# A vision tower layer on eight cores: image 0's patches requested together, tokenizer weights by another queue, new instruction orders

**Profiler page.** One profiled execution on the slowest core, in us unless ns is written; L12 is line 12 of the kernel. 1 busy time (PEld: TensorE's weight loads), 2 busy tenths in 40 slices (PEclk: granted clock), 3 DMA queues, 4 the chain that ended last, 5 costly groups with the idle time before them and its releaser, 6 DMA issues.

```text
span 411.3 us, 9093 instructions; the slowest of 8 cores (406.6 to 411.3 us)
## 1 busy us (share of the span) xinstructions
PE 351.3 (85%) x3000; PEld 213.9 (52%) x3000; DVE 299.8 (73%) x843; ACT 259.9 (63%) x573; POOL 302.8 (74%) x408
## 2 busy tenths in 40 slices
PE   5678977769786999999898999999998997878875
PEld 2554744334244765454567554545574564564644
DVE  0439969578887796989996786999889974545523
ACT  2353458777865778778646866886768868433140
POOL 4381577689989799998696879978889999470500
PEclk9999989999988999999999999999999999899999
DMA  7399110957682694757736721598587557900421
GB/s 181 91 268 288 39 41 2 209 91 135 108 130 53 117 130 78 103 105 122 124 67 151 128 46 35 102 130 140 93 159 129 109 96 134 131 12 0 59 77 44
DMA packets 138030, 43.78 MB, mean 106 GB/s; under 512 B 124444, under 2 KB 136448, under 8 KB 137984
## 3 DMA queue, kind: packets, MB, share of 16 engines
q1 hardware_dynamic: 137984, 43.21, 56.5%
HBM read 12.03 MB, written 1.81 MB: 34 GB/s over the span
## 4 chain that ended last, share of the span: by engine, by line
POOL 31%; PE 16%; DVE 14%; DMA 13%; issue 10%; SPq 8%; ACT 6%; DVEq 0%; POOLq 0%; ACTq 0%
POOL parts L2576 14%; DMA probsT<-parts 8%; POOL probs L2567 6%; DMA patches<-xt 4%; DVE probs L1904 3%; PE rest L561 2%; POOL patches_l L2518 2%; POOL sw L2591 2%; PE rest L563 2%; PE rest L562 2%; SPq L400 2%; POOL sw_hl L2598 2%; DMA identb_s<-identb 2%; DVE score L1873 2%; ACT parts L1359 1%
## 5 line engine op out<-in xcount | busy, mean ns | idle before, releaser
L2576 POOL TENSOR_TENSOR parts<-probs,parts 128x441 f16<-128x441 f32 x112 | 113.2, 1039 | 15.1 <-ACT parts L1359 14.1
L1349 ACT ACTIVATE probs<-probs,nmx 128x441 f32<-128x441 f32 x112 | 72.8, 653 | 12.8 <-DVE nmx L1904 12.6
L1359 ACT ACTIVATE parts<-probs 128x441 f16<-128x441 f32 x112 | 59.2, 569 | 31.7 <-DMA probsT<-parts 21.9
L2567 POOL TENSOR_SCALAR probs<-probs,rec 128x441 f32<-128x441 f32 x112 | 69.4, 638 | 11.7 <-DVE rec L1912 11.7
L1904 DVE CUSTOM_DVE_ANT_0 probs<-scores,mask 128x441 f32<-128x441 f32 x112 | 63.8, 612 | 15.0 <-POOL parts L2576 6.2
L2518 POOL TENSOR_TENSOR patches_l<-patches,patches_h 128x768 f16<-128x768 f32 x16 | 26.4, 1660 | 17.6 <-ACT patches_h L1275 17.6
L1873 DVE MATCH_REPLACE8 score<-top,score 128x441 f32<-128x441 f32 x64 | 38.0, 602 | 0.0
L1871 DVE MAX8 top<-score 128x8 f32<-128x441 f32 x64 | 36.2, 607 | 0.3
L561 PE MATMUL front<-wtok_h,patches_h 128*128 128x256 f16 x96 | 26.9, 280 | 6.7 <-POOL patches_l L2518 6.1
L561 PE MATMUL front<-zT_h,wqkv_h 128*128 128x441 f16 x64 | 22.5, 351 | 6.5 <-DVE q_l L1783 3.3
L562 PE MATMUL front<-wtok_l,patches_h 128*128 128x256 f16 x96 | 26.9, 280 | 0.0
(11 more groups left out here) (311 smaller groups left out, 1109.6 us busy)
## 6 DMA issues: line engine op xcount, KB each, us to landing
patches<-xt SPq DMA_DIRECT2D x12, 384.0 KB, 5.4
patches<-xt SPq DMA_DIRECT2D x8, 192.0 KB, 4.0
out<-h SPq DMA_DIRECT2D x3, 384.0 KB
probsT<-wqkv SPq DMA_DIRECT2D x1, 1024.0 KB, 8.5
probsT<-parts SPq DMA_TRANSPOSE x62, 4.2
probsT<-wqkv SPq DMA_DIRECT2D x1, 512.0 KB, 9.5
probsT<-wfx SPq DMA_DIRECT2D x1, 512.0 KB, 9.2
probsT<-wxT SPq DMA_DIRECT2D x1, 512.0 KB, 10.2
```

Source lines behind the costliest of these rows:

```text
L1349: A_(probs[probs_place(i, s)][:, j, :], probs[probs_place(i, s)][:, j, :], ACT.Exp, scale=-1.0, bias=nmx[:, n:n + 1], accum_out=den[:, n:n ...
L1359: A_(parts[s % 2][:, 0, j * NP:j * NP + TOKENS], probs[probs_place(i, s)][:, j, :], ACT.Copy).then_inc(part_high, 1)
L2567: G_.tensor_scalar(probs[probs_place(i, s)][:, j, :], probs[probs_place(i, s)][:, j, :], rec[:, n:n + 1], 1.0, ALU.mult, ALU.mult).then_in ...
L2576: G_.tensor_tensor(parts[s % 2][:, 1, own], probs[probs_place(i, s)][:, j, :], parts[s % 2][:, 0, own], ALU.subtract)\
```

**Starting point.**

| | us |
|---|---|
| median of 3 runs | 413.71 (413.26 to 415.9) |
| the profiled execution's own time | 413.74 |
| span in the profile, slowest core | 411.3 (the cores: 406.6 to 411.3) |
| TensorE (PE) busy | 351.3 (85% of the span) |
| VectorE (DVE) busy | 299.8 (73%) |
| ScalarE (ACT) busy | 259.9 (63%) |
| GpSimd (POOL) busy | 302.8 (74%) |
| largest line of the chain that ended last | GpSimd's low part of the probabilities, 14% of the span |
| second largest | the transposing DMA of those parts, 8% |

**Computes.**

```python
h = patches @ W.T + b                                   # 441 x 768 by 768 x 256
x = layernorm(h)
d2 = x2[:, :, None] + x2[:, None, :] - 2.0 * einsum('bnc,bmc->bnm', x, x)
adj = top_k(-(d2 + big * eye), 32)                      # the 32 nearest
q, k, v = split(x @ Wqkv, 3)                            # 8 heads of 64
attn = softmax(where(adj, q @ k.T * SCALE, -inf))
h = h + (attn @ v) @ Wout + bout
x = layernorm(h)
fx_mid, x_mid = x @ W_fx + b_fx, x @ W_x + b_x
slice_weights = softmax((x_mid @ W_slice + b_slice) / temp)
slice_token = einsum('bhnc,bhng->bhgc', fx_mid, slice_weights) / (slice_norm + 1e-5)
attn = softmax(einsum('bhgc,bhkc->bhgk', slice_token @ W_q, slice_token @ W_k) * SCALE)
out_x = einsum('bhgc,bhng->bhnc', attn @ (slice_token @ W_v), slice_weights)
h = h + out_x @ W_out + b_out
```

**Change tried.**

1. Image 0's third and fourth patch tiles get memory of their own (inside `score`, not yet in use), so that image 0's four tiles are asked for with no wait, and image 1's first two wait only for image 0's first two.
2. The two halves of the tokenizer weights are loaded by ScalarE's DMA queue, each with its own semaphore. ScalarE splits a half when it has come, and TensorE's first product starts on the first half. The waits for the remaining first constants move to where they are used.
3. The exponentials of the token attention are written to the second half of the "s2" PSUM bank instead of to SBUF, and that bank is freed one step later.
4. All five programs and both slot lists have a new order; the fillers (matmuls without use, `keep_warm`) are fewer at the start and more at the end.

```diff
+        wtok_in, early_in = [[sem(f"{x}{n}") for n in range(2)] for x in ("wtok_in", "early_in")]
...
+        early = [score[:, :, :].rearrange("p t n -> p (t n)")[:, n * KT * P:(n + 1) * KT * P]
+                 .rearrange("p (k n) -> p k n", k=KT) for n in range(2)]
+
+        def patches_of(i, t):
+
+            return early[t - 2] if i == 0 and t >= 2 else patches[t % 2][:]
+
+        def patches_arrived(i, t):
+
+            if i == 0:
+                return (early_in[t - 2], (16, 32)[t - 2]) if t >= 2 else (patches_in[t], 16)
+            n = 32 * i - 16 + (16, 32)[t // 2] if t % 2 == 0 else 48 * i - 32 + (16, 48)[t // 2]
+            return patches_in[t % 2], n
...
             def load(i, t):
 
-                if i * NT + t >= 2:
-                    sp.wait_ge(patch_low, i * NT + t - 1)
+                if i > 0:
+                    sp.wait_ge(patch_low, t + 1 if i == 1 and t < 2 else i * NT + t - 1)
                     take_wait()
...
             def load_first():
-                sp.dma_start(*first_consts[0]).then_inc(first_in, 16)
                 load(0, 0)
-                for t, dram in first_consts[1:]:
+                load(0, 1)
+                for t, dram in first_consts[2:]:
                     sp.dma_start(t, dram).then_inc(first_in, 16)
-                load(0, 1)
...
             load(2, 0)
+            load(2, 1)
             turn(0, 0)
-            load(2, 1)
-            load(2, 2)
             turn(0, 1)
...
+            def keep_warm_last(n):
+
+                pe.wait_ge(*front.gone(*FRONT_SLOTS[-2]))
+                take_wait()
+                keep_warm(n, front.bank(*FRONT_SLOTS[-2]))
+
             def tok(i, t):
-                if i == t == 0:
-                    pe.wait_ge(wtok_high, 2)
-                    keep_warm(3, front.bank("tok", 0, 0))
-                    pe.wait_ge(wtok_split, 2)
                 pe.wait_ge(patch_low, i * NT + t + 1)
                 bank_ = empty(front, "tok", i, t)
                 for k in range(KT):
+                    if i == t == k == 0:
+                        pe.wait_ge(wtok_high, 1)
+                        keep_warm(3, bank_)
+                    if i == t == 0 and k % (KT // 2) == 0:
+                        pe.wait_ge(wtok_split, 1 + k // (KT // 2))
...
+            for n in range(2):
+                act.dma_start(*first_consts[n]).then_inc(wtok_in[n], 16)
             A_(den[:, 0:1], width_s[:, 0:1], ACT.Exp, scale=0.0)
 
             def setup_tok(n):
-                act.wait_ge(first_in, 16 * len(first_consts))
+                act.wait_ge(wtok_in[n], 16)
...
             def token_exp(i):
-                act.wait_ge(*rest.gone("s2", i, 0))
+                act.wait_ge(attn_shifted, i + 1)
+                aexp = rest.bank("s2", i, 0)[:, PAIRS * SLICES:2 * PAIRS * SLICES].rearrange("p (c k) -> p c k", c=PAIRS)
                 A_(aexp, ash, ACT.Exp, scale=SCALE).then_inc(attn_exped, 1)
...
             setup_rest(1)
             setup_bias()
+            low_patches(1, 2)
+            setup_logits()
+            low_patches(1, 3)
             root1(1, 0)
+            scale_probs(0, 0)
             root1(1, 1)
-            scale_probs(0, 0)
```

More of the change, by code:

```diff
@@ L275, in build @@
         flat = attnT[:, :, :].rearrange("p a b -> p (a b)")
-        ash, aexp = [flat[:, n * 256:(n + 1) * 256].rearrange("p (c k) -> p c k", c=PAIRS) for n in range(2)]
+        ash = flat[:, 0:256].rearrange("p (c k) -> p c k", c=PAIRS)
         flat = probsT[:, :, :, :, :].rearrange("p a b c d -> p (a b c d)").bitcast(fp32)
@@ L589, in warm_up @@
             def warm_up():
-                for _ in range(4):
+                for _ in range(3):
                     mm(setup_banks[0][:, :], width_s[:], token[:, :, :], start=True, stop=True)
@@ L948, in _ @@
             tok(0, 3)
-            keep_warm_for(8, front, "tok", 1, 0)
+            keep_warm_for(4, front, "tok", 1, 0)
             tok(1, 0)
@@ L955, in _ @@
             gram(0, 1)
-            gram(0, 2)
             qk(0, "k", 0)
             qk(0, "k", 1)
-            keep_warm(6, score_banks[0])
             setup()
+            gram(0, 2)
+            tok(1, 1)
+            gram(0, 3)
             qk(0, "q", 0)
-            gram(0, 3)
             qk(0, "q", 1)
-            tok(1, 1)
+            qk(0, "q", 2)
+            scores(0, 0)
+            scores(0, 1)
             tok(1, 2)
             tok(1, 3)
-            scores(0, 0)
-            scores(0, 1)
+            scores(0, 2)
             vals(0, 0)
             vals(0, 1)
-            qk(0, "q", 2)
+            scores(0, 3)
             vals(0, 2)
+            keep_warm_for(7, rest, "pv", 0, 0)
+            vals(0, 3)
             qk(0, "k", 2)
-            scores(0, 2)
-            scores(0, 3)
-            vals(0, 3)
+            keep_warm_for(4, rest, "pv", 0, 0)
+            turn_z(1, 0)
             scores(0, 4)
-            qk(0, "k", 3)
[L979 to L985, removed]
+            scores(0, 5)
+            keep_warm_for(3, rest, "pv", 0, 0)
+            norms(1)
+            scores(0, 6)
+            turn_z(1, 1)
+            qk(0, "k", 3)
             gram(1, 0)
@@ L988, in _ @@
             scores(0, 7)
+            qk(0, "q", 3)
+            qk(1, "q", 0)
             scores(0, 8)
+            scores(0, 9)
+            pv(0, 0)
+            qk(1, "q", 1)
+            scores(0, 10)
+            scores(0, 11)
             qk(1, "k", 0)
             qk(1, "k", 1)
+            pv(0, 1)
+            scores(0, 12)
             gram(1, 2)
-            pv(0, 0)
             gram(1, 3)
[L995 to L1002, removed]
             scores(0, 13)
             qk(1, "q", 2)
+            scores(1, 0)
             qk(1, "q", 3)
+            scores(1, 1)
             qk(1, "k", 2)
-            scores(1, 0)
-            scores(1, 1)
             pv(0, 2)
+            scores(1, 2)
+            scores(1, 3)
             vals(1, 0)
-            scores(1, 2)
-            vals(1, 1)
-            scores(1, 3)
             pv(0, 3)
+            scores(1, 4)
+            scores(1, 5)
             proj(0, 0)
             proj(0, 1)
+            scores(1, 6)
             proj(0, 2)
+            proj(0, 3)
             tok(2, 0)
-            proj(0, 3)
-            scores(1, 4)
-            scores(1, 5)
             turn_z2(0, 0)
@@ L1046, in _ @@
             gram(2, 1)
+            fxs(0, 2)
             qk(2, "q", 0)
             qk(2, "q", 1)
+            scores(1, 9)
+            fxs(0, 3)
             pv(1, 0)
@@ L1081, in _ @@
             outputs(0, 2)
+            pv(1, 3)
+            scores(2, 3)
             outputs(0, 3)
-            pv(1, 3)
             vals(2, 1)
+            scores(2, 4)
+            scores(2, 5)
             proj(1, 0)
             proj(1, 1)
-            scores(2, 4)
-            scores(2, 5)
             proj(1, 2)
+            tok(3, 0)
             proj(1, 3)
-            tok(3, 0)
+            turn_z2(1, 0)
             tok(3, 1)
-            turn_z2(1, 0)
-            vals(2, 2)
-            vals(2, 3)
             logits(1, 0)
-            turn_z2(1, 1)
+            logits(1, 1)
             scores(2, 6)
             scores(2, 7)
-            logits(1, 1)
+            turn_z2(1, 1)
+            fxs(1, 0)
+            vals(2, 2)
             tok(3, 2)
+            tok(3, 3)
+            turn_z(3, 0)
+            logits(1, 2)
             scores(2, 8)
-            fxs(1, 0)
-            tok(3, 3)
-            logits(1, 2)
             scores(2, 9)
+            vals(2, 3)
             logits(1, 3)
+            turn_z(3, 1)
             fxs(1, 1)
-            turn_z(3, 0)
-            turn_z(3, 1)
             fxs(1, 2)
-            fxs(1, 3)
             norms(3)
@@ L1115, in _ @@
             gram(3, 1)
-            qk(3, "k", 0)
+            fxs(1, 3)
             pv(2, 0)
+            qk(3, "q", 0)
+            qk(3, "q", 1)
             scores(2, 10)
             scores(2, 11)
-            qk(3, "q", 0)
-            qk(3, "q", 1)
+            qk(3, "k", 0)
             tokens(1, 0)
             tokens(1, 1)
+            scores(2, 12)
+            scores(2, 13)
+            qk(3, "q", 2)
+            token_tr(1)
             qk(3, "k", 1)
+            token_q(1)
             qk(3, "k", 2)
-            token_tr(1)
-            scores(2, 12)
-            token_q(1)
-            scores(2, 13)
             token_scores(1)
@@ L1132, in _ @@
             gram(3, 2)
+            gram(3, 3)
+            attn_tr(1)
+            qk(3, "q", 3)
+            blend(1)
             scores(3, 0)
-            attn_tr(1)
-            qk(3, "q", 2)
-            blend(1)
-            gram(3, 3)
+            scores(3, 1)
             mixes(1, 0)
             mixes(1, 1)
-            qk(3, "q", 3)
-            scores(3, 1)
+            qk(3, "k", 3)
+            pv(2, 2)
             scores(3, 2)
-            pv(2, 2)
-            qk(3, "k", 3)
             outputs(1, 0)
@@ L1504, in _ @@
             high_parts(0, 5)
```

(277 more changed lines are left out.)

611 lines of the change are left out of this document (263 added, 348 removed), and 17 rows, old and new, of the table FRONT_SLOTS.

**After the run.** New time over old: 0.9609, so faster.

The changed kernel takes 398.83 us (median of 4, 397.48 to 398.94), the kernel before 414.8 us beside it (median of 4). The ratio is 0.9609, with a 95% interval of 0.9563 to 0.9655. Every median here is taken over the executions that no die spent at a lower granted clock; the few others took 3 to 7% longer. The profiled execution of the changed kernel took 398.94 us, with a span of 396.9 us on its slowest core, core 7.

What follows compares the result with a forecast made beforehand. The prediction saw image 0's late patch tiles and qkv weights holding up the start, with DMA first idle, then saturated, and no slack behind. It summed 413.7 - 6 - 0.5 - 1 to about 406.5 us, range 400 to 412.5 us.

Steps and rivals of the forecast that it cites:

- the term of the new orders: Rewritten call orders over the whole kernel: not priceable from the profile rows, put at 1 us gained, give or take 4.
- the term of the earlier loads: Start of the kernel: loads moved into the idle DMA stretch begin image 0's attention about 6 us earlier.
- the free DMA bandwidth between 10 and 20 us: Start: DMA engines only 0.35 busy at 85 GB/s; filling this was to save 6.5 to 7 us of the saturated stretch.
- up to 5.4 us: Start, ScalarE: image 0's fourth tile could be split this much earlier, the sum of its and its forerunner's waits.
- The transfer of 11.24 us: Image 1's second tile, said to land this slowly in the DMA crowd, on the chain to the first low part, 68.61 us.
- 1.8 to 2.25 MB: Start: data that would move earlier if the 10 us at 85 GB/s ran at 266 to 310 GB/s.
- an earlier start reaches the end, as nothing behind it has slack: After the start: no slack resets the pipeline, so nearly all of the roughly 6 us should reach the end.
- The exponentials in PSUM, set at 0 to 1 us with the fillers: Token attention's exponentials in PSUM and the tail's fillers: together 0 to 1 us gained, entered as 0.5 us.
- The route to a slower kernel: VectorE's and GpSimd's new orders cost 2 us in each of four images, about 417 us; slower by over 1%: chance 0.10.

**Why the prediction was wrong.**

The prediction had the direction right and the size wrong: 406.5 us forecast, 398.8 us measured, below the range. The step that failed is the term of the new orders, set at 1 us, give or take 4, where they measured 8.4 us alone; beside it the term of the earlier loads, set at 6 us by themselves, measured 0.8 us, within the noise.

**The main cause is the new order of the calls, which the prediction could not price and set at 1 us, give or take 4.** With the new orders alone, on the old loads, the kernel took 405.6 us, 8.4 us less than the 414.0 us of before. With the new orders kept only up to the end of image 0's attention, it took 409.5 us, so 10.7 of the 16 us come from the order of the calls behind that point. In image 2 TensorE had been idle 5.2 of 85.5 us and GpSimd 12.7 us, much of it waiting for VectorE's reciprocals; with the new order it was 1.3 and 5.3 us. When 4.3 us of matmuls without use were added there, image 2 grew by 3.3 us in the changed kernel and by 1.3 us in the kernel before: the gaps that had been there were gone. Which of the moved calls did this is not shown; call lists, slot lists and fillers were changed together. In image 1, 4.9 us of GpSimd's work on the logit weights had been moved into the start, where GpSimd waits anyway. With it put back alone the kernel took 403.1 us, 4.3 us more; moved, but with the old order behind it, image 1 was no more than 0.6 us shorter than before (81.2 for 81.8 us).

**The step "the earlier loads start image 0's attention 6 us earlier, and nearly all of it reaches the end" failed as it was argued.** With the new loads and the old orders the kernel took 413.2 us, a ratio of 0.9967 with an interval up to 1.0002. The first attention step was done 2.1 us earlier, not 6. The prediction took the free DMA bandwidth between 10 and 20 us for time won. But the tokenizer weights, now issued 3.2 us later (0.72 to 3.92 us for the first half) and sharing the DMA engines with four patch tiles, landed after 6.9 and 8.4 us instead of 3.2 and 5.4, the first tokenizer tile was finished 2.4 us later and the fourth at the same time; and the qkv weights, which did come earlier, were not touched before 29.7 us because of their place in ScalarE's list. The new order splits them at 22.0 us, and with it the same loads, with the exponentials in PSUM, are worth 6.7 us (405.6 to 398.8 us); with the new order and the old loads ScalarE stood still for 8.74 us ahead of that split. So the 6 us came out near the right size only together with the order, and by another way than the prediction gave, which is luck.

**Two rows were misread.** The prediction took ScalarE's splits at 19.39 and 22.17 us for image 0's third and fourth tile and added their two waits to "up to 5.4 us". They are image 0's fourth and image 1's first tile; counting the splits from the start would have shown it. The fourth tile's split came no earlier in the median of the cores (19.0 us both times). The transfer of 11.24 us is image 1's third tile, asked for at 30.00 us, and not the second, which was asked for at 28.88 us and landed at 40.13 us, as slowly. Two sums are off as well, by little: 1.8 to 2.25 MB at 266 and 310 GB/s are 6.8 to 7.3 us, not 6.5 to 7, and the terms add up to 406.2 us, not 406.5.

**That an earlier start reaches the end, as nothing behind it has slack, held with the new orders only.** There the loads make the start 5.8 us shorter, and at the end of the run the medians of the spans differ by 6.9 us. With the old orders the start was 2.1 us shorter, but image 0 then took 1.0 us and the tail 1.7 us more, and the medians of the spans are equal within 0.3 us.

**The exponentials in PSUM, set at 0 to 1 us with the fillers, gained nothing that shows.** With the old slot order they cost the tail 1.7 us: the bank is freed later, and the second block of token values waits 2.1 us for it. The new slot order only takes this cost away (8.2 us before and 8.3 us after, from the tokens to the transposed attention). The fillers of the tail were not tested by themselves; the tail is 56.3 us long, for 55.9 us before.

**The route to a slower kernel, new orders that make steps wait for one another for 2 us in every image, did not occur.** No image is longer with the new orders than before.

**What to carry to other kernels.**

When every engine is 63 to 85% busy and none is full, the order of the calls is itself a term of the sum: count, per stage, the idle time of the busiest engine, since a better order can bring back up to that much, here 4.8 us of the 5.2 to 5.4 us that TensorE stood idle in image 2. A load that is made earlier pays only when its first reader stands at the right place in its engine's list, so look for the reader and for what it waits behind before the free bandwidth is counted as time. And one-time work should go where its engine waits anyway, although this frees nothing if the other engines' lists don't let them follow.

**What the runs showed of the hardware that was not expected.**

- A second queue gave the tokenizer weights no priority. Issued at 3.92 us and later, beside four patch tiles on the other queue, the two halves took 6.7 and 8.6 us to land in the changed kernel, against 3.2 and 5.4 us from the one queue with less asked for beside it. But the second queue had a share of its own: the first half landed at 10.63 us, and the tile of the same size that SyncE had asked for 0.2 us earlier, at 3.73 us, landed at 12.58 us.
- TensorE's granted clock fell in the start after stretches with idle time. With the orders alone it was 0.57 between 30 and 40 us, near the lower level of 1.2 of 2.4 GHz, after a stretch in which TensorE was busy 4.63 of 10 us. In the changed kernel it was 0.66 between 10 and 15 us, where before it was 1.00; between 5 and 10 us TensorE had been busy 3.75 and 4.10 us. With the new loads and the old orders it fell as well (0.55, after 3.32 us), so the new lists are not needed for it.
- The cores end the first attention step of the kernel before between 67.0 and 71.4 us, and one core ended it at 70.6 us in one execution and at 67.1 us in a kernel whose instructions up to there were the same (core 3). The length of image 2 agrees within 0.6 us over the cores of the kernel before (85.2 to 85.7 us). A stretch that holds the change so shows a price of 1 to 3 us better than the whole time does.
